# Attention's head phase: loop bodies of eight groups in an inner loop, where they were of sixteen

## The chip, the cores and the metric

One core of one Trainium2 chip runs the whole program. The metric is the device time of one execution in microseconds (us). Matmuls, reductions and elementwise work run on TensorE (PE, with its weight loads as PEld), VectorE (DVE), ScalarE (ACT) and GpSimd (POOL); SyncE (SP) issues plain DMAs. Each engine has a sequencer of its own that reads one stream of instructions, waits on semaphores, works on registers and branches.

## The reference

Four graph networks follow each other on 12,500 nodes of 64 features, each with a residual and a layernorm: SAGE convolutions, three rounds of normalised propagation, two hops of relational attention, and an edge MLP. The change touches the attention alone. Its core, for 200,000 edges:

```python
def _agg(entity_emb, relation_emb, W, head, tail, edge_type):
    n = entity_emb.shape[0]
    a_input = jnp.concatenate([entity_emb[head], entity_emb[tail]], axis=-1)
    e = jnp.sum(a_input @ W * relation_emb[edge_type], axis=-1)
    e = jax.nn.leaky_relu(e, LEAKY_SLOPE)
    m = jax.ops.segment_max(e, head, num_segments=n)
    ex = jnp.exp(e - m[head])
    denom = jax.ops.segment_sum(ex, head, num_segments=n)
    alpha = ex / denom[head]
    agg_emb = jax.ops.segment_sum(entity_emb[tail] * alpha[:, None], head, num_segments=n)
    return agg_emb + entity_emb
for _ in range(N_HOPS):
    ent = _agg(ent, relation_emb, W, head, tail, edge_type)
    ent = _l2_normalize(ent)
    entity_res_emb = RES_LAMBDA * entity_res_emb + ent
```

## The kernel before, in words

Edges are sorted by node and laid out in `NG` = 544 groups. A group is 128 partitions of `C` = 4 edges each, and all its edges have heads in one block of 128 nodes. `attention_pass(hop)`, called once per hop, is the head phase. It walks over the 544 groups and adds each group's weighted messages to the accumulator of its block, with a running minimum (`low`) that stands for the segment's maximum. `QG` = 136 is the number of quads of groups.

All five engines run a written-out software pipeline over the groups. There is no scheduler: the order is that of the code, and semaphores (`q["..."]`, one count per group or quad) tie the engines together. For group t the steps are these.

- SyncE loads the one-hot matrices `OH_a` of a quad (L1324), two buffers.
- ScalarE copies the quad's indices to `gidx` (`stage`, L1342), three quads ahead. It copies the edge types of eight groups as float to `relf_a` (`types`, L1345), two buffers. It writes the mask from the one-hots into `Va` (L1352), copies the turned weights from PSUM to `SW` (L1359), and takes two exponentials: of the scores (L1370) and of the factor (L1375).
- GpSimd waits for a quad's indices and gathers its far messages into one of four buffers `Ma[u]` by four indirect DMAs (L1332), which count in the semaphore `s_ag[u]`.
- TensorE, in its `step(t)`: `score_rows(t-2)` spreads scores over rows (L1392), `weighted_sum(t-4)` multiplies the weights with the far messages in `Ma` (L1411), `turn_weights(t-3)` transposes the weights (L1401), and `near_part(t)` gives the near part of the score (L1423). The last writes one PSUM bank, and so waits for VectorE's selection of the group before.
- VectorE, in its `step(t)`: `select(t+4)` picks the value of each edge's type out of that bank (L1448, four instructions, each with an accumulator read), `add(t)` adds to the accumulator (L1502), `add_far(t+4)` adds the far part from `Ma` (L1459, waits on `s_ag` once per quad), `masked(t+3)` (L1469), `leaky(t+4)` (L1476), `descent(t+2)` (L1484) and `lowest(t+3)` (L1492).

The helper `schedule(eng, n, unroll, lead, extra, step)` writes the first `unroll` groups out, then a loop (`Fori`, whose branch and register steps carry line 92) with a body of `unroll` groups, then the rest written out. VectorE, TensorE and ScalarE use `unroll` = 16 here. The numbers of buffers that `step` needs (`Ma[u // 4]`, four buffers of a quad each) are Python constants of the body, which is why a body has 16 groups: four quads. `block_of` (L899) loads the block numbers of eight groups into registers, once per eight groups on VectorE and on TensorE.

Each engine has other loops before and after. VectorE's in the counts pass (`gather_pass` with `counts=True`, its one-hots are L1029) is named below. "First pass" and "second pass" are `attention_pass` of hop 0 and hop 1.

## Time and profile before

| | us |
|---|---|
| median of 3 runs | 17117.7 (17109.35 to 17128.87) |
| the profiled execution, its own time | 17117.8 |
| its span in the profile | 17115.6 |
| VectorE busy | 12224.2 (71%) |
| TensorE busy | 11759.2 (69%) |
| ScalarE busy | 6594.9 (39%) |
| GpSimd busy | 6134.4 (36%) |

The profile is of one execution. The page gives each engine's busy time, the costliest groups of instructions and the DMA queues. The trace behind it can be asked for a stretch of time, a line of the kernel, the waits and the timeline. In a group of instructions the idle time just before them stands behind a bar, with what released them. "Issue" there means that the engine waited for nothing that the profile shows. An engine's name with a q (DVEq) is its sequencer: register steps (ALU_OP, FUSED_REGOPS), branches (COMPARE_BRANCH) and loads of registers. They are not counted as busy. The queues named "instruction" carry the engines' own code. Head phases run from about 11290 to 12850 us and from about 13605 to 15265 us of the span.

### The profile page before, as it was taken

The numbers are of one execution on the slowest core, as the hardware profiler recorded it, in microseconds if no ns is written. First come the engines' busy times: TensorE is split into PE (matmuls) and PEld (weight loads), VectorE is DVE, ScalarE is ACT, GpSimd is POOL, SyncE is SP. The second block draws the span as 40 slices with busy tenths as digits, with TensorE's granted clock in tenths as the row PEclk, the third lists the DMA queues.
The fourth block names the chain that finished last, engine by engine and source line by source line (L and its number), as shares of the span: only waits on it lengthen the run. The fifth ranks groups of instructions, "written<-read, shape, count | busy, mean of one in ns | idle before, by whom it ended". The sixth has DMA issues, their size and how long they took to land. (4 is left out here: it accounts for less than half of the span.)

```text
span 17115.6 us, 361104 instructions
## 1 busy us (share of the span) xinstructions
PE 11759.2 (69%) x80912; PEld 9128.9 (53%) x80913; DVE 12224.2 (71%) x55073; ACT 6594.9 (39%) x16986; POOL 6134.4 (36%) x6549
## 2 busy tenths in 40 slices
PE   2677773266567547656655754888887888868998
PEld 2566663234544334433433433877777766756665
DVE  5766664367867876787787787778786777775666
ACT  0122220054046016205404600766665655644444
POOL 0577776603711730470271173233331233310000
PEclk9655555576578567657756755999998989978999
DMA  4011113576555557664554453843335633322222
GB/s 194 19 27 27 27 27 108 149 274 238 154 126 181 156 114 272 199 149 145 168 156 133 175 156 88 252 141 94 93 92 160 204 87 88 87 62 60 73 72 64
DMA packets 1294270, 2178.65 MB, mean 127 GB/s; under 512 B 169896, under 2 KB 945006, under 8 KB 1293550
## 3 DMA queue, kind: packets, MB, share of 16 engines
q1 hardware_dynamic: 999918, 1423.27, 24.8%
q0 software_dynamic: 293888, 751.22, 17.8%
q14 instruction: 421, 3.45, 0.1%
q8 instruction: 43, 0.70, 0.0%
HBM read 1193.72 MB, written 980.15 MB: 127 GB/s over the span
## 5 line engine op out<-in xcount | busy, mean ns | idle before, releaser
L1011 POOL DMA_INDIRECT work<-msg,gidx x2720 | 2624.2, 965 | 4511.9 <-ACT gidx L1000 3780.7
L1077 PE MATMUL ps<-work,za 128*128 128x192 bf16 x10880 | 1815.9, 343 | 1806.1 <-DVE za L1029 1091.3
L958 DVE TENSOR_SCALAR work<-ps,iota_p 128x512 bf16<-128x512 f32 x2720 | 1986.9, 749 | 1016.4 <-PE ps L905 988.2
L968 ACT CAST work<-ps 128x768 bf16<-128x768 f32 x2720 | 2111.4, 800 | 1072.4 <-PE ps L944 1031.6
L1077 PEld LDWEIGHTS ps<-work,za 128*128 128x128 bf16 x10880 | 1267.2, 130 | 2207.5 <-DVE za L1029 1216.8
L944 PE MATMUL ps<-za,work 128*128 x10880 | 1749.0, 297 | 624.8 <-DVE work L958 518.0
L1029 DVE TENSOR_SCALAR za<-iota,za 128x128 bf16<-128x128 bf16 x10880 | 2145.9, 286 | 33.3 <-ACT za L1003 33.3
L944 PEld LDWEIGHTS ps<-za,work 128*128 128x128 bf16 x10880 | 1089.7, 115 | 1511.7 <-issue 1383.6
L1332 POOL DMA_INDIRECT work<-msg,gidx x1088 | 1028.2, 945 | 2207.7 <-ACT gidx L1342 1940.3
L568 POOL DMA_INDIRECT rec_a<-work x1568 | 1557.7, 993 | 506.9 <-issue 476.5
L1448 DVE SCALAR_TENSOR_TENSOR work<-work,ps 128x96 f32<-128x96 f32 x4352 | 1110.6, 311 | 640.3 <-issue 355.8
L1045 DVE TENSOR_REDUCE work<-ps 128x64 f32<-128x192 f32 x2720 | 961.6, 354 | 575.6 <-PE ps L1077 467.8
L1411 PE MATMUL ps<-work,za 128*128 128x65 f32 x8704 | 1232.6, 287 | 29.0 <-ACT za L1359 3.1
L1411 PEld LDWEIGHTS ps<-work,za 128*128 128x128 f32 x8704 | 1132.3, 203 | 183.6 <-ACT za L1359 168.5
L1208 PE MATMUL ps<-za,work 128*128 x8704 | 1032.0, 278 | 156.8 <-ACT work L1189 154.2
L1208 PEld LDWEIGHTS ps<-za,work 128*128 128x128 f32 x8704 | 994.4, 192 | 194.4 <-issue 193.6
L1253 DVE SCALAR_TENSOR_TENSOR work<-iota_n,work 128x32 f32<-128x32 f32 x4352 | 850.9, 255 | 323.0 <-ACT work L1235 287.0
L437 DVE SCALAR_TENSOR_TENSOR work<-ps,work,za 128x128 f32<-128x128 f32 (+1 forms) x1568 | 561.4, 415 | 585.3 <-PE ps L524 585.2
L1359 ACT COPY za<-ps 128x512 f32<-128x512 f32 x1088 | 637.6, 586 | 862.1 <-PE ps L1401 859.4
L905 PE MATMUL ps<-rows_b,ident 68*128 68x512 bf16 x1632 | 807.2, 496 | 234.9 <-PEq L174 217.6
L1370 ACT ACTIVATE za<-za,work 128x512 f32<-128x512 f32 x1088 | 778.3, 715 | 333.9 <-DVE work L1492 333.9
L541 PE MATMUL ps<-work 98*128 98x98 f32 x3136 | 888.9, 439 | 0.0
(285 smaller groups left out, 23341.9 us busy)
## 6 DMA issues: line engine op xcount, KB each, us to landing
msg<-work SPq DMA_DIRECT2D x1360, 384.0 KB, 2.4
work<-oh_kept_b SPq DMA_DIRECT2D x408, 512.0 KB, 4.3
msg<-work SPq DMA_DIRECT2D x544, 264.0 KB, 3.5
za<-oh_kept_a SPq DMA_DIRECT2D x272, 512.0 KB, 3.9
oh_kept_a<-work SPq DMA_DIRECT2D x272, 256.0 KB, 2.5
oh_kept_b<-work SPq DMA_DIRECT2D x272, 256.0 KB, 2.5
work<-msg,gidx POOLq DMA_INDIRECT x3808
rec_a<-nodes SPq DMA_DIRECT2D x68, 576.0 KB, 16.4
```

Of the source, the lines that this page charges most:

```text
L568: pool.indirect_dma_start(rec_a[:, :], bass.IndirectOffsetOnAxis(nidx[f][:, k:k + 1], 0), stage[f][:, k * RW:(k + 1) * RW], None).then_inc ...
L944: last = nc.tensor.matmul(to, oht(u)[:, j * P:(j + 1) * P], T3[:, bass.ds(blk[0][u], 1), :], start=True, stop=True)
L958: nc.vector.tensor_scalar(oht(u), row_bank[u % 4], iota_p[:], None, ALU.is_equal).then_inc(q["oht"], 1)
L968: nc.scalar.copy(EV[u // 2][:, (u % 2) * C * W3:(u % 2 + 1) * C * W3].rearrange("p (h w) -> p h w", h=2), ps2[1 + u % 2][:].rearrange("p ( ...
L1011: pool.indirect_dma_start(M[u][:, k * C * W3:(k + 1) * C * W3], None, msg3[:, :], bass.IndirectOffsetOnAxis(gidx[u][:, k:k + 1], 0)).then_ ...
L1029: last = nc.vector.tensor_scalar(S[u % 4][:, j * P:(j + 1) * P], iota16[:, :], locf[u // 4][:, k:k + 1], None, ALU.is_equal)
L1045: nc.vector.tensor_reduce(part_sum[u % 2], ps[4 + u % 4][:, 0:W3].rearrange("p (s w) -> p w s", w=D), AX, ALU.add).then_inc(q["sum"], 1)
L1077: last = nc.tensor.matmul(ps[4 + u % 4][:, 0:W3], S[u % 4][:, j * P:(j + 1) * P], m[:, j * W3:(j + 1) * W3], start=(j == 0), stop=(j == C ...
L1208: last = nc.tensor.matmul(ps[2 + u % 4][:, j * 98:(j + 1) * 98], OHT_x[u % 4][:, j * P:(j + 1) * P], T98[:, bass.ds(blk[0][u], 1), :], sta ...
L1332: pool.indirect_dma_start(Ma[u][:, k * C * WA:(k + 1) * C * WA], None, msg[WA][:, :], bass.IndirectOffsetOnAxis(gidx[u][:, k:k + 1], 0)).t ...
L1411: last = nc.tensor.matmul(ps[6 + u % 2][:, 0:D + 1], SW[u % 2][:, j * P:(j + 1) * P], m[:, j * WA:j * WA + D + 1], start=(j == 0), stop=(j ...
L1448: nc.vector.scalar_tensor_tensor(out=junk_a[u % 2][:, j * 3 * REL:(j + 1) * 3 * REL], in0=iota3, scalar=relf_a[u // 8][:, (u % 8) * C + j: ...
```

## The change

`schedule_halves` takes the place of `schedule` for TensorE and VectorE in the head phase. It has the same 16 groups written out in front and the same number of loop trips of 16 groups, but the trip is now an inner loop of two halves with a body of eight groups. The half h (0 or 1) is a register in the body, so the buffer of `Ma` is found by a register too: `slot` gives its number, and `MaV` is a view of the four buffers with the buffer as a dimension. The edge types are now kept in two buffers of four groups instead of eight, so ScalarE makes `types` copies twice as often, six groups ahead. VectorE can't name one of four semaphores `s_ag` by a register, so GpSimd waits for the gathers of each quad to land and counts them in one new semaphore, `mg`, for which VectorE waits.

```diff
+def schedule_halves(eng, n, lead, extra, step):
+
+    for t in range(16):
+        step(t, t % 8, t // 8, t // 8 % 2)
+    loops = (n - lead) // 16 - 1
+    with eng.Fori(0, loops, 1) as i:
+        with eng.Fori(0, 2, 1) as h:
+            for u in range(8):
+                step(i * 16 + h * 8 + (16 + u), u, i * 2 + h + 2, h)
+    for t in range(16 * (loops + 1), n + extra):
+        step(t, t % 8, t // 8, t // 8 % 2)
+
+
+def slot(t, k, u, h):
+
+    if static(t):
+        return (t + k) // 4 % 4
+    n = (u + k) // 4
+    return {-1: h * -2 + 3, 0: h * 2, 1: h * 2 + 1, 2: h * -2 + 2}[n]
...
-        relf_a = [lay.take(8 * C) for _ in range(2)]
+        relf_a = [lay.take(4 * C) for _ in range(2)]
+        MaV = work_sb[:, 0:16 * C * WA].rearrange("p (f g j w) -> p f g j w", f=4, g=4, j=C)
...
+                        pool.wait_ge(s_ag[u], d0 + 64 * (turn + 1))
+                        pool.sem_inc(q["mg"], 1)
                     schedule(pool, QG, 4, 0, 0, step)
-                    for f in range(4):
-                        pool.wait_ge(s_ag[f], d0 + 64 * (QG // 4))
...
-                        if u % 8 == 4 and there(t + 4, NG):
-                            act.wait_ge(q["sel"], C * (b0 + t - 4))
-                            types(turn * 2 + u // 8 + 1, (u // 8 + 1) % 2)
+                        if u % 4 == 2 and there(t + 6, NG):
+                            act.wait_ge(q["sel"], C * (b0 + t + 2))
+                            types(turn * 4 + (u + 6) // 4, (u + 6) // 4 % 2)
...
                         for j in range(C):
                             last = nc.tensor.matmul(ps[6 + u % 2][:, 0:D + 1], SW[u % 2][:, j * P:(j + 1) * P],
-                                                    m[:, j * WA:j * WA + D + 1], start=(j == 0), stop=(j == C - 1))
+                                                    MaV[:, bass.ds(f, 1), u % 4, j, 0:D + 1], start=(j == 0), stop=(j == C - 1))
...
-                    schedule(pe, NG, 16, 0, 4, step)
+                    schedule_halves(pe, NG, 0, 4, step)
...
-                            dve.wait_ge(s_ag[u // 4], d0 + 64 * (turn + 1))
+                            dve.wait_ge(q["mg"], i0 + turn * 2 + u // 4 + 1)
                         dve.wait_ge(q["sel"], C * (b0 + t + 1))
-                        m = Ma[u // 4][:, (u % 4) * C * WA:(u % 4 + 1) * C * WA]
                         nc.vector.scalar_tensor_tensor(
-                            out=x4[u % 2], in0=pe4[u % 2], scalar=-1.0,
-                            in1=m.rearrange("p (j w) -> p j w", w=WA)[:, :, WA - 1], op0=ALU.mult, op1=ALU.subtract
+                            out=x4[u % 2].unsqueeze(1), in0=pe4[u % 2].unsqueeze(1), scalar=-1.0,
+                            in1=MaV[:, bass.ds(f, 1), u % 4, :, WA - 1], op0=ALU.mult, op1=ALU.subtract
                             ).then_inc(q["xf"], 1)
...
-                    schedule(dve, NG, 16, 4, 0, step)
+                    schedule_halves(dve, NG, 4, 0, step)
```

In the built program the changed lines stand 21 to 22 further down (L1448 before is L1470 after, L1411 is L1433). Names in the rows below: `work` holds `Ma` and the small tiles, `ps` is PSUM, `za` the masks, weights and accumulator, and what stands in brackets are the semaphores waited for.

VectorE, the last group of the loop's body in the first pass, before:

```order
L1446 REGISTER_ALU
L1448 SCALAR_TENSOR_TENSOR work<-work,ps 128x96 [waits s_a_p]
L1448 SCALAR_TENSOR_TENSOR work<-work,ps 128x96 x3
L1502 ISA [waits s_a_acc,s_a_out,s_a_fac]
L1502 SCALAR_TENSOR_TENSOR za<-za,work,ps 128x65
L1457 REGISTER_ALU
L1459 SCALAR_TENSOR_TENSOR work<-work 128x4 [waits s_a_sel]
```

and its end, where the body's only branch goes back 16 groups:

```order
L1492 REGISTER_ALU [waits s_a_ex,s_a_v]
L1492 SCALAR_TENSOR_TENSOR work<-work,fresh 128x1
L92 REGISTER_ALU
L92 COMPARE_AND_BRANCH
L1448 SCALAR_TENSOR_TENSOR work<-work,ps 128x96 [waits s_a_p]
```

The same group now:

```order
L1468 REGISTER_ALU
L1470 SCALAR_TENSOR_TENSOR work<-work,ps 128x96 [waits s_a_p]
L1470 SCALAR_TENSOR_TENSOR work<-work,ps 128x96 x3
L1523 ISA [waits s_a_acc,s_a_out,s_a_fac]
L1523 SCALAR_TENSOR_TENSOR za<-za,work,ps 128x65
L1479 REGISTER_ALU
L1480 ISA [waits s_a_sel]
L1480 SCALAR_TENSOR_TENSOR work<-work 128x4
```

and its end:

```order
L1513 REGISTER_ALU [waits s_a_ex,s_a_v]
L1513 SCALAR_TENSOR_TENSOR work<-work,fresh 128x1
L109 REGISTER_ALU
L109 COMPARE_AND_BRANCH
L108 REGISTER_ALU
L108 COMPARE_AND_BRANCH
L1470 SCALAR_TENSOR_TENSOR work<-work,ps 128x96 [waits s_a_p,s_a_rf]
```

A register step (ISA) has come in front of `add_far`'s instruction and has taken its wait. The first branch (L109) goes back eight groups, the second (L108) back to the start of the inner loop. Counted with every wait and register step, VectorE's body had 333 instructions in the first pass and 335 in the second; the inner body has 177 and 179.

TensorE, `score_rows` and `weighted_sum` of an ordinary group in the loop, before:

```order
L1392 MATMUL ps<-ident,work 128x128 [waits s_a_v,s_a_l]
L1392 MATMUL ps<-ident,work 128x128 x3
L1411 MATMUL ps<-work,za 128x65 [waits s_a_acc,s_a_sw]
L1411 MATMUL ps<-work,za 128x65 x3
L1401 MATMUL ps<-ident,za 128x128 [waits s_a_sw,s_a_ex]
```

and now:

```order
L1415 MATMUL ps<-ident,work 128x128 [waits s_a_v,s_a_l]
L1415 MATMUL ps<-ident,work 128x128 x3
L1433 ISA [waits s_a_acc,s_a_sw]
L1433 MATMUL ps<-work,za 128x65
L1433 ISA
L1433 MATMUL ps<-work,za 128x65
L1433 ISA
L1433 MATMUL ps<-work,za 128x65
L1433 ISA
L1433 MATMUL ps<-work,za 128x65
L1424 MATMUL ps<-ident,za 128x128 [waits s_a_sw,s_a_ex]
```

Each matmul of `weighted_sum` has a register step of its own in front, and the first of the four has taken the waits. TensorE's body had 346 instructions before lowering and has 207 for half the groups.

## Rows read from the trace of the kernel before

**Rows 1.** Line 92 on VectorE, both passes: count, ns min/median/max, first and last start.

```profile
L92 DVEq COMPARE_BRANCH  x32: 60/68/74, 11383.3 to 12817.0; - x32
...
L92 DVEq COMPARE_BRANCH  x32: 60/68/68, 13695.1 to 15230.2; - x32
```

**Rows 2.** Timeline, a loop end of pass one: start us, us, instruction [idle before <-releaser].

```profile
11802.00 0.32 DVE L1448 SCALAR_TENSOR_TENSOR work<-work,ps 128x96 f32<-128x96 f32 x1 [4.09 <-issue]
...
11803.17 0.34 PE L1423 MATMUL ps<-nodes,za 128*128 x4 [2.84 <-DVE work L1448]
...
11804.65 1.12 PE L1392 MATMUL ps<-ident,work 128*128 128x128 f32 x4 [1.15 <-DVE work L1476]
...
11804.93 0.72 ACT L1370 ACTIVATE za<-za,work 128x512 f32<-128x512 f32 x1 [3.37 <-DVE work L1492]
```

**Rows 3.** Timeline, a loop end of pass two.

```profile
14046.92 0.32 DVE L1448 SCALAR_TENSOR_TENSOR work<-work,ps 128x96 f32<-128x96 f32 x1 [4.72 <-issue]
...
14049.39 0.31 DVE L1448 SCALAR_TENSOR_TENSOR work<-work,ps 128x96 f32<-128x96 f32 x1 [1.91 <-issue]
...
14052.25 0.72 ACT L1370 ACTIVATE za<-za,work 128x512 f32<-128x512 f32 x1 [6.42 <-DVE work L1492]
```

**Rows 4.** Timeline of ScalarE between two loop ends, pass one.

```profile
11871.96 0.59 ACT L1359 COPY za<-ps 128x512 f32<-128x512 f32 x1 [0.66 <-PE ps L1401]
...
11872.98 0.18 ACT L1342 COPY gidx<-idx_a 128x4 int32 x1
...
11874.53 0.59 ACT L1359 COPY za<-ps 128x512 f32<-128x512 f32 x1 [0.66 <-PE ps L1401]
...
11875.54 0.21 ACT L1345 CAST work<-rel_a 128x32 f32 x1
...
11877.12 0.59 ACT L1359 COPY za<-ps 128x512 f32<-128x512 f32 x1 [0.66 <-PE ps L1401]
...
11889.77 0.59 ACT L1359 COPY za<-ps 128x512 f32<-128x512 f32 x1 [0.65 <-issue]
...
11892.24 0.59 ACT L1359 COPY za<-ps 128x512 f32<-128x512 f32 x1 [0.65 <-PE ps L1401]
```

**Rows 5.** Instruction groups, pass one: busy us, mean ns | idle us before them <-releasers.

```profile
L1448 DVE SCALAR_TENSOR_TENSOR work<-work,ps 128x96 f32<-128x96 f32 x1954 | 497.2, 311 | 251.6 <-issue 130.6 <-PE ps L1423 112.5
```

**Rows 6.** DMA queues over one loop trip, pass one, pass two: packets, MB, share.

```profile
q14 instruction: 5, 0.04, 0.3%
...
q14 instruction: 6, 0.05, 0.3%
```

**Rows 7.** VectorE in the counts pass: line 92, then an instruction group.

```profile
L92 DVEq COMPARE_BRANCH  x30: 56/56/56, 4177.4 to 4788.7; - x30
L92 DVEq FUSED_REGOPS  x30: 85/85/85, 4177.7 to 4789.0; - x30
...
L1029 DVE TENSOR_SCALAR za<-iota,za 128x128 bf16<-128x128 bf16 x1939 | 373.1, 285 | 0.0
```

**Rows 8.** Windows: us; busy PE, PEld, DVE, ACT, POOL; PEclk; DMA share; GB/s.

```profile
11383.00:12817.00 1434.00, 1229.58 (x9926) 1056.97 (x9925) 1146.11 (x7445) 923.12 (x2170) 468.64 (x496) 0.92 0.35 93
13695.00:15230.00 1535.00, 1233.69 (x9921) 1058.28 (x9919) 1155.02 (x7440) 923.11 (x2170) 468.77 (x496) 0.90 0.32 87
```

**Rows 9.** TensorE in pass one: two rows of the timeline, then one of line 1423.

```profile
11819.50 1.10 PE L1411 MATMUL ps<-work,za 128*128 128x65 f32 x8
...
11820.64 0.42 PEld L1401 LDWEIGHTS ps<-ident,za 128*128 128x128 f32 x4 [0.17 <-ACT za L1370]
...
L1423 PEldq FUSED_REGOPS  x15: 46/46/46, 11852.0 to 11889.2; - x15
```

**Rows 10.** GpSimd's line 1332 in pass one: its gathers and its waits.

```profile
L1332 POOL DMA_INDIRECT work<-msg,gidx x487: 940/946/955, 11389.1 to 12796.9; - x163
...
  ACT gidx L1342: 828.6, 121
```

**Rows 11.** The page's DMA issues: count, KB each, median us from issue to landing.

```profile
za<-oh_kept_a SPq DMA_DIRECT2D x272, 512.0 KB, 3.9
```

30

More of the change, by code:

```diff
@@ L1293, in build @@
         FLOOR = 1.0e29
-        q_a = {n: sem("s_a_" + n) for n in ("ix", "mask", "rf", "p", "sel", "xf", "l", "lb", "v", "low", "step",
+        q_a = {n: sem("s_a_" + n) for n in ("ix", "mg", "mask", "rf", "p", "sel", "xf", "l", "lb", "v", "low", "step",
                                             "ex", "fac", "wt", "sw", "out", "acc", "go")}
@@ L1305, in attention_pass @@
         def attention_pass(hop):
-            o, b0, i0, r0, d0 = "a", hop * NG, hop * QG, hop * NR, hop * (QG // 4) * 64
+            o, b0, i0, d0 = "a", hop * NG, hop * QG, hop * (QG // 4) * 64
             l0 = hop * (QG // 2) * 16
@@ L1378, in _ @@
                     types(0, 0)
+                    types(1, 1)
                     mask(0, 0, 0)
@@ L1512, in step @@
                         if there(t + 4, NG):
-                            add_far(t + 4, u4, turn + (u + 4) // 16)
+                            add_far(t + 4, u4, turn + (u + 4) // 8, slot(t, 4, u, h))
                         if there(t + 3, NG):
```

31 lines of the change are left out of this document (15 added, 16 removed).

## The prediction

> **What bounds the kernel now.** I read the page first, for the stretches in which attention's head phase runs, then the waits and the timeline of VectorE there, then the branches and the instruction DMAs. A "trip" below is one run of VectorE's 16-group loop body.
>
> The phase runs twice, once per hop. VectorE's loop branches 32 times in each pass, over 1433.7 us in the first and 1535.1 us in the second [rows 1]. That is 31 intervals of 46.25 and 49.52 us a trip, or 2.89 and 3.10 us a group.
>
> What a group needs without disturbance stands in ScalarE's timeline [rows 4]. Its copy of the turned weights (L1359) starts every 2.47 us (11889.77 to 11892.24). When a `stage` copy (L1342) lies between, the distance is 2.57 us, and with a `types` cast (L1345) 2.59 us. The reader is to see a ring of two engines: TensorE's turn (L1401) waits 0.17 us for ScalarE's exponential [rows 9], and ScalarE's copy waits 0.66 us for that turn. VectorE has a little room: 1146.11 us busy over 31 x 16 = 496 groups [rows 8] is 2.31 us a group. So 16 groups should take 16 x 2.47 + 4 x 0.10 + 2 x 0.12 = 40.16 us. The loop takes 6.1 us more in the first pass and 9.4 us more in the second.
>
> The timeline at a loop's end shows the missing time. In the first pass VectorE stands idle 4.09 us on "issue" before the first L1448 behind the branch. It waits for no one. TensorE's near part then comes 2.84 us late, its next transposes 1.15 us, and take 1.12 us for the four, ScalarE's exponential 3.37 us [rows 2]. In the second pass there are two such stops, 4.72 and 1.91 us, and the exponential is 6.42 us late [rows 3]. Over the whole first loop "issue" holds 130.6 us of VectorE's time before L1448 [rows 5]. The granted clock over the two loops is 0.92 and 0.90 [rows 8].
>
> The stop is the engine's code being fetched again. The queue named instruction moves 5 packets in a trip of the first pass and 6 in one of the second [rows 6] of 8 KB each. Between two branches the trace of VectorE has 397 records in the first pass and 399 in the second (counted in the trace, sequencer's included). The loop of the counts pass has 207. There the branch starts at 4177.4 and the register step behind it at 4177.7, and L1029, the first instruction of the body, has 0.0 us of idle time over 1939 instructions [rows 7]; the trace has no instruction packet in that stretch. All other VectorE loops have 180 records or fewer, and none has a gap over 0.28 us behind its branch. TensorE's own loop, with 730 records, shows no gap either.
>
> In the first pass the packets that come while VectorE runs fall near records 85, 219 and 341 behind the branch, in the second near 8, 143 and 270, so a packet holds some 128 instructions. A trip of the first pass then touches four such blocks and prefetches a fifth. The counts loop touches three and prefetches a fourth, without a fetch per trip. So three blocks stay and four don't.
>
> **The change part by part.**
>
> *VectorE's body.* 333 instructions in the built program become 177 (335 become 179 in the second pass). L1448's form leaves a second record for each of its four per group, so 397 becomes 177 + 32 = 209 and 399 becomes 211. The outer loop adds 3 in front and 2 behind. 216 instructions can touch three blocks at most, as the counts loop's 207 do, which pay nothing. I take the stops and their echo on TensorE and ScalarE as gone, and a trip of 16 groups as 40.16 us. Lower bound: 16 x 2.47 = 39.52 us, the ring with nothing between. Upper bound: a stop stays, which is a rival.
>
> *Edges.* There are two inner branches and an outer one per 16 groups instead of one. A branch and the register step behind it lie 0.3 us apart in the sequencer [rows 7], and the engine had work queued over it. The outer edge adds a count, a branch, two moves and a jump, some 0.5 us as an estimate from that distance (five steps at a third of it each). VectorE's room of 2.47 - 2.31 = 0.16 us a group covers most. I take 0.25 us per 16 groups, between 0 and 1.1 (all of it bare). [...]
>
> *ScalarE's `types`.* Four casts per 16 groups instead of two, each in the ring: +2 x 0.12 = 0.24 us [rows 4]. The casts are half as wide, so 0.20 would also do. The new wait on `sel` is for selections that VectorE makes ahead of the `low` which the next exponential waits for anyway: 0.
>
> *GpSimd.* It now waits for each four gathers to land, then counts. Four gathers take 4 x 0.95 us and three steps of 0.3 us, about 4.7 us, per four groups (9.9 us), and the engine waited 828.6 us for indices, 6.8 us each time [rows 10]. The nearest landing time is 3.9 us, of the one-hot tiles [rows 11]; with it a round is some 8.7 us of 9.9. A gather is issued eight groups, some 20 us, ahead of its use. Cost 0; if this cover were gone, VectorE would wait at `add_far`.
>
> *Register steps on VectorE.* One more in front of `add_far`, which now takes the wait on `sel`. The step before the engine's start costs about 0.05 us where nothing is queued: 2.36 us a group, still under 2.47. Cost 0, upper bound 0.05 x 16 = 0.8 us.
>
> *Register steps on TensorE.* Four more per group, one ahead of each matmul of `weighted_sum`. One takes 46 ns [rows 9]. The engine takes 1.10 us for the eight passes that these four matmuls make, 0.27 us a matmul [rows 9], so only the first step delays anything. The 0.17 us that the turn behind them waits for ScalarE cover one step. Cost 0. Upper bound: four in a row at up to twice 46 ns, 0.37 us, less the 0.17, is 0.20 us a group.
>
> *Outside the loops*, 32 groups a pass: some eight more casts per pass and one more at the start, 1 to 2 us in all, and the same unrolled code.
>
> **Sum.** 40.16 + 0.25 + 0.24 = 40.65 us per 16 groups. First pass 31 x (46.25 - 40.65) = 174 us, second 31 x (49.52 - 40.65) = 275 us, less 1: 448 us. The profiled execution took 17117.8 us, the runs' median is 17117.7. Forecast **16670 us**.
>
> **Rivals.**
>
> *A: the register steps reach the ring.* If TensorE's queue takes the four steps in a row, or slows matmuls addressed by a register, up to 0.20 us a group come on the ring, 200 us over the 992 groups: 16670 to 16870. For it: TensorE's slack is only 0.17 us. Against it: `near_part` (L1423) has had such a step all along, and its four matmuls, addressed by a register, take 0.34 us together [rows 2]. It decides once the delay passes 0.17 us.
>
> *B: the stop stays at every branch (slower).* The place is VectorE's branches, now 63 taken per pass instead of 31. If a body over three blocks misses too, a stop with its echo costs what it does now, 63 x (6.1 + 9.4) = 977 us against 480 before: 17118 + 497 + 9 = about 17620. It beats the gain once more than half of the branches stop. Against it: the counts loop, three blocks, 0.0 us [rows 7]. [...]
>
> *C: one pass keeps a stop* by where its code falls in the blocks: 31 x 6.1 = 190 us or 63 x 6.1 = 384 us come back, 16860 to 17050. Against it: 216 instructions cannot touch four blocks.
>
> *D: the change does not shrink the body.* The built program excludes it (177 against 333).
>
> **Numbers.** Forecast 0.84, A 0.10, B 0.03, C 0.03. The low end takes trips of 39.52: 31 x (46.25 + 49.52 - 79.04) = 519, so 16599. The high end adds 0.8 us per trip for VectorE's edges and 0.06 us a group for TensorE's steps, 50 + 60, so 16780: it takes in half of A. About 0.2% (34 us) is what a measurement can tell from no change. Faster 0.96 (forecast, A and C), same 0.01, slower 0.03 (B).
>
> **What would show it.** Right: no idle on "issue" over 0.5 us before the select behind a branch; no instruction packets in the loops; L1359's successor every 2.47 us through the edges; two inner trips in 40.4 to 41 us in both passes alike, and a clock above 0.92 there. Wrong in a step: a distance over 2.5 us in every group (A), stops of 4 us at each inner branch (B) or in one pass (C), GpSimd's gathers ending waits of VectorE.

## The result and the profile after

| | before | after |
|---|---|---|
| median of the runs, us | 17123.3 (17109.35 to 17136.21, 4 runs) | 16814.5 (16804.68 to 16828.65, 4 runs) |
| ratio, 95% interval | | 0.982 (0.9803 to 0.9837) |
| profiled execution, us | 17117.8 | 16804.7, span 16802.9 |

The change is faster by 309 us. The forecast was 448 us, 16670, with a range to 16780: the direction was right, the size was not, and 16814 lies outside the range.

The windows of the two loops after (columns as in [rows 8]):

```profile
11380.00:12700.00 1320.00, 1138.92 (x9855) 1010.99 (x9855) 1169.39 (x7393) 925.64 (x2218) 465.46 (x494) 0.98 0.37 99
13590.00:14900.00 1310.00, 1115.42 (x9789) 993.31 (x9789) 1165.50 (x7340) 919.56 (x2204) 461.13 (x488) 0.98 0.37 100
```

The granted clock of TensorE is 0.98 in both, against 0.92 and 0.90 [rows 8]. VectorE is busy 1169.39 of 1320 us (89%); it was busy 80% and 75% of the loops before. What a group takes of it has risen too: the first window holds 7393 / 15 = 493 groups (fifteen of its records make a group), 2.37 us each instead of 2.31.

The loop's steps on VectorE in the first pass, then the inner branch in the second; the columns are those of [rows 1]. L108 is the outer loop, L109 the inner one:

```profile
L108 DVEq COMPARE_BRANCH  x32: 43/63/63, 11382.6 to 12710.9; - x32
...
L109 DVEq FUSED_REGOPS  x64: 182/182/182, 11341.0 to 12690.3; - x64
...
L109 DVEq COMPARE_BRANCH  x64: 50/53/63, 11361.6 to 12710.8; - x64
...
L109 DVEq COMPARE_BRANCH  x64: 50/53/63, 13569.8 to 14917.4; - x64
```

There are 63 intervals of eight groups: (12710.8 - 11361.6) / 63 = 21.42 us and (14917.4 - 13569.8) / 63 = 21.39 us, so 42.83 and 42.78 us per 16 groups, alike in both passes, where the forecast said 40.65. Each half also has a register step of 182 ns (FUSED_REGOPS). The excess is 2.18 and 2.13 us, times 31 in each pass 134 us of the 139 missing. The miss lies in the trip, not at the ends.

The DMA queues between 11400 and 12700 us, in place of [rows 6], are only these two:

```profile
q0 software_dynamic: 23273, 65.57, 21.4%
q1 hardware_dynamic: 17424, 63.45, 15.6%
```

The queue named instruction does not appear: no code is fetched in the loop. The page counts 78 of its packets on VectorE's queue in the whole run; the page of before had 421. That part of the forecast came true in full.

Two groups of VectorE's instructions between 11380 and 12600 us (columns as in [rows 5]):

```profile
L1470 DVE SCALAR_TENSOR_TENSOR work<-work,ps 128x96 f32<-128x96 f32 x1821 | 461.4, 308 | 93.0 <-PE ps L1445 48.5 <-ACT work L1367 25.2 <-issue 19.3
...
L1480 DVE SCALAR_TENSOR_TENSOR work<-work 128x4 f32<-128x4 f32 x455 | 75.3, 165 | 1.4
```

L1448 of before is L1470 now. Its idle time on "issue" has fallen from 130.6 us [rows 5] to 19.3. The 48.5 us on TensorE are waits for the near part. Below, a "plain" group is one with neither a branch nor a load of block numbers in it; the inner edge is the step from one half to the next (branch L109 alone), the outer edge the one with both branches. The timeline of VectorE over a plain group and the start of the next, then over an inner edge, then over an outer one (the second record of a select and the READ records left out):

```profile
11900.93 0.27 DVE L1523 SCALAR_TENSOR_TENSOR za<-za,work,ps 128x65 f32 x1
11901.17 0.17 DVE L1480 SCALAR_TENSOR_TENSOR work<-work 128x4 f32<-128x4 f32 x1
11901.40 0.69 DVE L1490 CUSTOM_DVE_ANT_0 za<-ps,za 128x512 f32<-128x512 f32 x1
...
11902.02 0.16 DVE L1497 SCALAR_TENSOR_TENSOR work<-work 128x4 f32<-128x4 f32 x1
...
11903.53 0.31 DVE L1470 SCALAR_TENSOR_TENSOR work<-work,ps 128x96 f32<-128x96 f32 x1 [1.05 <-PE ps L1445]
...
11919.32 0.32 DVE L1470 SCALAR_TENSOR_TENSOR work<-work,ps 128x96 f32<-128x96 f32 x1 [0.62 <-issue]
...
11920.63 0.28 DVE L1523 SCALAR_TENSOR_TENSOR za<-za,work,ps 128x65 f32 x1 [0.28 <-issue]
11920.92 0.17 DVE L1480 SCALAR_TENSOR_TENSOR work<-work 128x4 f32<-128x4 f32 x1
11921.22 0.69 DVE L1490 CUSTOM_DVE_ANT_0 za<-ps,za 128x512 f32<-128x512 f32 x1
...
11940.48 0.32 DVE L1470 SCALAR_TENSOR_TENSOR work<-work,ps 128x96 f32<-128x96 f32 x1 [0.93 <-ACT work L1367]
...
11941.79 0.28 DVE L1523 SCALAR_TENSOR_TENSOR za<-za,work,ps 128x65 f32 x1 [0.28 <-issue]
```

In the plain group `add` (L1523) starts at 11900.93, `add_far` (L1480) 0.24 us later, `masked` (L1490) 0.23 us after that. No idle time is printed, since such gaps are small, but the experiments show that they are most of what was lost. At the inner edge VectorE idles 0.62 us on "issue" and 0.28 more before `add`, where its load of block numbers stands; at the outer edge 0.93 and 0.28. The 0.93 is put down to ScalarE's `types`, which the trace shows done about 10 us earlier, so I count it to the edge as well.

The 1.05 us before the last L1470 of the plain group have another cause. The granted clock in the 82 us before that wait and in the wait (columns as in [rows 8]):

```profile
11818.30:11900.00 81.70, 69.97 (x622) 61.69 (x621) 73.41 (x466) 58.79 (x142) 27.64 (x30) 1.00 0.36 102
11900.20:11903.50 3.30, 3.30 (x20) 3.23 (x19) 2.21 (x15) 1.02 (x3) 2.45 (x3) 0.50 0.21 54
```

The granted clock falls from 1.00 to 0.50 for 3.4 us, and TensorE's near part comes late by it. In the trace this happens in 15 of the 31 trips of the first loop and in 13 of the second. Each time TensorE had just stood idle 1.0 to 1.3 us before its score rows (L1415), waiting for VectorE, which had passed one of its edges 3.5 to 4.1 us before. Most such idle stretches bring no fall: 17 of the 63 in the first pass do, and 13 of the 64 in the second. A trip without a fall takes 41.98 us in the first pass and 42.18 in the second, a trip with one about 1.45 us more, 46 us in all over both passes.

ScalarE's copy of the turned weights, in place of [rows 4], and GpSimd's waits, in place of [rows 10]:

```profile
11874.90 0.58 ACT L1381 COPY za<-ps 128x512 f32<-128x512 f32 x1 [0.66 <-PE ps L1424]
...
11877.48 0.58 ACT L1381 COPY za<-ps 128x512 f32<-128x512 f32 x1 [0.66 <-PE ps L1424]
...
11880.62 0.58 ACT L1381 COPY za<-ps 128x512 f32<-128x512 f32 x1 [0.88 <-PE ps L1424]
...
11883.09 0.58 ACT L1381 COPY za<-ps 128x512 f32<-128x512 f32 x1 [0.66 <-PE ps L1424]
...
L1354 POOL DMA_INDIRECT work<-msg,gidx x494: 940/946/955, 11379.3 to 12699.7; - x165
...
  ACT gidx L1364: 696.0, 116
...
  DMA work<-msg,gidx: 37.0, 7
```

Between edges the copy still comes every 2.47 us (11880.62 to 11883.09), but 3.14 us pass once (11877.48 to 11880.62). GpSimd waited 37.0 us for its gathers to land, in seven places, and 696.0 us for indices.

### The profile page after: what moved, and what is told of

The parts are those of the page before. It is cut to its first block and busy times, and to the rows that moved or that the text cites. A ratio compares the mean times of both kernels' runs of the same rounds, so it can differ in the third digit from the quotient of the medians.

```text
span 16802.9 us, 367996 instructions
## 1 busy us (share of the span) xinstructions
PE 11599.6 (69%) x80912; PEld 9067.4 (54%) x80913; DVE 12287.8 (73%) x55073; ACT 6608.6 (39%) x17122; POOL 6129.0 (36%) x6549
## 5 line engine op out<-in xcount | busy, mean ns | idle before, releaser
L1470 DVE SCALAR_TENSOR_TENSOR work<-work,ps 128x96 f32<-128x96 f32 x4352 | 1102.6, 308 | 218.9 <-PE ps L1445 122.9
L1433 PE MATMUL ps<-work,za 128*128 (+1 forms) x8704 | 1159.0, 277 | 7.7 <-ACT za L1381 4.1
L1433 PEld LDWEIGHTS ps<-work,za 128*128 128x128 f32 x8704 | 1085.6, 196 | 65.5 <-issue 39.2
L1415 PE MATMUL ps<-ident,work 128*128 128x128 f32 x4352 | 715.4, 288 | 324.0 <-DVE work L1497 305.5
```

The source lines that it names most:

```text
L1433: last = nc.tensor.matmul(ps[6 + u % 2][:, 0:D + 1], SW[u % 2][:, j * P:(j + 1) * P], MaV[:, bass.ds(f, 1), u % 4, j, 0:D + 1], start=(j = ...
L1470: nc.vector.scalar_tensor_tensor(out=junk_a[u % 2][:, j * 3 * REL:(j + 1) * 3 * REL], in0=iota3, scalar=relf_a[u // 4][:, (u % 4) * C + j: ...
```

## The experiments

e10_body_a and e11_body_b were run once, for their traces; each of the others has the median of four to ten runs beside that of the kernel before on the same chip. Since the kernel before itself gave 17119 to 17153 us on these chips, ratios are compared, not times.

**What makes a group 2.38 us: e1, e2, e3, e4**

e1_far_static takes the register's address out of `add_far`. It leaves out the far part of the scores.

```diff
-    in1=MaV[:, bass.ds(f, 1), u % 4, :, WA - 1], op0=ALU.mult, op1=ALU.subtract
+    in1=iota3[:, 0:C].unsqueeze(1), op0=ALU.mult, op1=ALU.subtract
```

> VectorE's step add_far reads its far part at a fixed place (four constants of the types' table) in place of a slot given by a register, so its register step goes; the wait for GpSimd's count stays. The far part of the scores is left out. Theory 1 (that register step, which holds the wait for select's results, costs 0.14 to 0.15 us a group and not 0.05, and makes VectorE the bound): the plain group falls from 2.38 to 2.24 us, the trip of 16 groups from 42.8 to about 40.6, and the time by 62 x 2.2 + some 20 groups at the ends = about 140 us, to 16675. Rival 2 (TensorE's four register steps a group): no change, 16815, with VectorE waiting for TensorE in place of the step. Rival 3 (the two inner and one outer loop edge): 16815 less 50 at most, the plain group 2.38 still or 2.24 with longer edges.

Measured: 16716.3 us, ratio 0.9765 (0.9749 to 0.9781). The inner branch on VectorE, first and second pass:

```profile
L109 DVEq COMPARE_BRANCH  x64: 50/53/63, 11344.2 to 12643.8; - x64
...
L109 DVEq COMPARE_BRANCH  x64: 50/53/74, 13498.6 to 14794.4; - x64
```

20.63 and 20.57 us per eight groups, 41.26 and 41.14 per 16: 1.6 us less than after the change, 31 x (1.57 + 1.64) = 99 us. That is theory 1, with two thirds of what it expected. The clock has a share in it: it falls in three trips of the first pass here and in one of the second, where it fell in 15 and 13. The trips without a fall take 41.12 and 41.10 us against 41.98 and 42.18, so about 60 of the 99 us are the register step's own and about 40 are falls of the clock that went with it.

e2_pe16 gives TensorE back its body of sixteen groups.

```diff
-    MaV[:, bass.ds(f, 1), u % 4, j, 0:D + 1], start=(j == 0), stop=(j == C - 1))
+    m[:, j * WA:j * WA + D + 1], start=(j == 0), stop=(j == C - 1))
...
-    schedule_halves(pe, NG, 0, 4, step)
+    schedule(pe, NG, 16, 0, 4, step)
```

> VectorE as in the changed kernel; TensorE goes back to bodies of sixteen groups with fixed addresses in weighted_sum. Theory 1 (VectorE's register step): the plain group stays at 2.38 us; only what TensorE adds at the edges goes, so 16815 to 16765. Rival 2 (TensorE's register steps are the loss): the trip falls from 42.8 to about 40.7 us and the time to 16685. If TensorE's own instruction fetch came back (1.1 us once in a trip, as before the change), it would show in the trace and cost up to 62 x 1.1 = 68 us: 16880.

Measured: 16798.9 us, 0.9812 (0.9796 to 0.9828). The interval overlaps that of the change (0.9803 to 0.9837): TensorE's four register steps and its edges are worth about 16 us by the medians, which the intervals can't tell from nothing. The plain group on VectorE stays at 2.38 us. The 1.1 us that the expectation calls TensorE's own instruction fetch are not one: in the loops of the kernel before, VectorE's queue q14 is the only instruction queue that moves packets, in those of e2_pe16 none does, and TensorE's stop of that length waits for VectorE (1.15 us in [rows 2]).

e3_late moves `add_far` behind `masked`.

```diff
-                        if there(t + 4, NG):
-                            add_far(t + 4, u4, turn + (u + 4) // 8, slot(t, 4, u, h))
                         if there(t + 3, NG):
                             masked(t + 3, u3)
                         if there(t + 4, NG):
+                            add_far(t + 4, u4, turn + (u + 4) // 8, slot(t, 4, u, h))
                             leaky(t + 4, u4)
```

> The changed kernel with VectorE's add_far put behind masked, so that its register step runs while the 0.69 us instruction of masked is at work. Theory 1a (the step costs because it waits for select's results with nothing else running): the plain group falls to 2.24 to 2.30 us and the time to 16680 to 16740. Theory 1b (the step takes VectorE's own time wherever it stands): no change, 16815. Rival 2 (TensorE's steps) and rival 3 (edges): no change, or slower by up to 30 us, since leaky and with it the next score rows start 0.1 us later in the chain.

Measured: 16844.7 us, 0.9834 (0.9817 to 0.985), no gain. Read alone it speaks for theory 1b, an instruction that costs 0.14 us wherever it stands. The timeline of VectorE over a plain group says otherwise:

```profile
11904.08 0.28 DVE L1523 SCALAR_TENSOR_TENSOR za<-za,work,ps 128x65 f32 x1
11904.27 0.68 DVE L1490 CUSTOM_DVE_ANT_0 za<-ps,za 128x512 f32<-128x512 f32 x1
...
11904.89 0.16 DVE L1480 SCALAR_TENSOR_TENSOR work<-work 128x4 f32<-128x4 f32 x1
11905.08 0.16 DVE L1497 SCALAR_TENSOR_TENSOR work<-work 128x4 f32<-128x4 f32 x1
11905.18 0.22 DVE L1505 SCALAR_TENSOR_TENSOR work<-work,fresh 128x1 f32<-128x1 f32 x1
```

`masked` now starts 0.19 us behind `add` and `add_far` 0.62 behind `masked`: nothing is lost in front of `add_far` any more. The loss has moved behind it: `leaky` (L1497), which reads what `add_far` writes, starts 0.19 us after `add_far` does, and `descent` (L1505) 0.10 after that. e6 below puts another instruction between the two.

e4_cols does without a register in `add_far` and leaves nothing out: ScalarE copies the far column of a quad to a small buffer at a fixed address. TensorE has its body of sixteen again, and GpSimd's count is gone.

```diff
+                    def far(t, u, turn):
+                        act.wait_ge(s_ag[u // 4], d0 + 64 * (turn + 1))
+                        if there(t - 8, NG):
+                            act.wait_ge(q["xf"], b0 + t - 4)
+                        nc.scalar.copy(farc[u // 4 % 2].rearrange("p (g j) -> p g j", j=C),
+                                       MaV[:, u // 4, :, :, WA - 1]).then_inc(q["mg"], 1)
...
+                        if u % 4 == 3 and there(t + 5, NG):
+                            far(t + 5, (u + 5) % 16, turn + (u + 5) // 16)
...
-    in1=MaV[:, bass.ds(f, 1), u % 4, :, WA - 1], op0=ALU.mult, op1=ALU.subtract
+    in1=farc[u // 4][:, (u % 4) * C:(u % 4 + 1) * C].unsqueeze(1), op0=ALU.mult, op1=ALU.subtract
```

> VectorE in bodies of eight groups with no register step in add_far: ScalarE copies the far column of four groups at a time (once its gathers have landed) to one of two small buffers, which add_far reads at fixed addresses; TensorE in bodies of sixteen with fixed addresses; GpSimd no longer counts. The result is the reference's. Theory 1: plain group 2.24 us, trip 40.3 to 40.7, time 16660 to 16690. Rival 2 gives the same here; rival 3 (edges of VectorE's loop) gives a trip of 42.0 or more, 16765 or more. A stall of ScalarE for a gather that lands late would show as idle time of its copy, 0.2 us of work x 4 a trip otherwise hidden.

Measured: 16718.1 us, 0.9763 (0.9747 to 0.978). The inner branch in the first pass:

```profile
L109 DVEq COMPARE_BRANCH  x64: 50/53/63, 11361.5 to 12652.8; - x64
```

20.50 us per eight groups, 40.99 per 16. Theory 1 holds, and the plain group is 2.24 us; the clock falls in no trip of either pass. But 40.3 to 40.7 was expected for the 16: 0.3 us more remain, which e5 takes up. The first 16 groups of a pass take 44.6 and 45.6 us, against 41.6 and 41.1 in e1_far_static; ScalarE waits there for two quads of gathers before its first step.

**What is left: e5, e6, e12**

e5_cols8 gives VectorE one loop over eight groups, and moves the second far copy behind ScalarE's first step.

```diff
-                    schedule_halves(dve, NG, 4, 0, step)
+                    schedule(dve, NG, 8, 4, 0, step)
```

> As e4_cols, but VectorE's loop is one loop over eight groups (66 trips, no inner loop), and ScalarE's second far copy is issued one group later, so that it holds up nothing at the start. Theory (what is left of the miss after the register step lies at the loop's edges): in e4_cols the group after the outer edge took 3.87 us and the one after the inner edge 3.42 us; with one edge of the inner kind per eight groups two take 3.42, so 16 groups take 40.97 - 0.45 = 40.5 us and both passes 31 x 2 x 0.45 = 28 us less; the start of each pass (44.6 and 45.6 us for the first 16 groups, against 41.6 and 41.1 in e1_far_static) gives back up to 3 us a pass: 16718 - 28 - 6 = 16685. Rival (the 3.87 comes from the load of block numbers and not from the edge): no change in the trip, 16712.

Measured: 16689.7 us, 0.9735 (0.9712 to 0.9758), the fastest version of all, 2.65% under the kernel before and 0.9% under the change by the ratios. Its branch, first pass:

```profile
L92 DVEq COMPARE_BRANCH  x66: 50/56/74, 11354.0 to 12669.5; - x66
```

(12669.5 - 11354.0) / 65 = 20.24 us per eight groups, 40.48 per 16, as expected. The group with an edge in it takes 3.20 us in the first pass; it took 3.87 (outer) and 3.42 (inner) in e4_cols (medians over the trips, from one `lowest` to the next). Of this gain of 0.89 us 0.51 arrives in the trip (40.99 to 40.48); the rest VectorE had made up before. So nesting the loop costs 0.5 us per 16 groups.

e6_late2 is e3_late with one instruction between `add_far` and `leaky`.

```diff
                         if there(t + 3, NG):
                             masked(t + 3, u3)
                         if there(t + 4, NG):
                             add_far(t + 4, u4, turn + (u + 4) // 8, slot(t, 4, u, h))
-                            leaky(t + 4, u4)
                         if there(t + 2, NG):
                             descent(t + 2, u2)
+                        if there(t + 4, NG):
+                            leaky(t + 4, u4)
```

> The changed kernel with the order masked, add_far, descent, leaky, lowest on VectorE: as e3_late, but one instruction stands between add_far and leaky, which reads what add_far writes. Theory 1b (an instruction whose address comes from a register takes 0.14 us of VectorE more, wherever it stands): plain group 2.38 us, time 16815 to 16845. Rival (in e3_late the register step itself was hidden by masked, and the 0.12 us came from leaky waiting for add_far's result: it began 0.195 us behind add_far there and 0.075 us behind masked's end before): plain group 2.24 to 2.30 us, time 16720 to 16760.

Measured: 16748.1 us, 0.9769 (0.9749 to 0.9789). The rival was right. The timeline over a plain group:

```profile
11900.46 0.28 DVE L1523 SCALAR_TENSOR_TENSOR za<-za,work,ps 128x65 f32 x1
11900.65 0.68 DVE L1490 CUSTOM_DVE_ANT_0 za<-ps,za 128x512 f32<-128x512 f32 x1
...
11901.26 0.16 DVE L1480 SCALAR_TENSOR_TENSOR work<-work 128x4 f32<-128x4 f32 x1
11901.34 0.21 DVE L1505 SCALAR_TENSOR_TENSOR work<-work,fresh 128x1 f32<-128x1 f32 x1
11901.47 0.15 DVE L1497 SCALAR_TENSOR_TENSOR work<-work 128x4 f32<-128x4 f32 x1
11901.64 0.22 DVE L1513 SCALAR_TENSOR_TENSOR work<-work,fresh 128x1 f32<-128x1 f32 x1
11901.77 0.31 DVE L1470 SCALAR_TENSOR_TENSOR work<-work,ps 128x96 f32<-128x96 f32 x1
```

Four kernels side by side, medians over 176 to 190 plain groups of the first pass, from the start of the named instruction to that of the next, us (the four selects ahead of them take 0.94 in all four):

| | add | add_far | masked | leaky | descent | lowest | group |
|---|---|---|---|---|---|---|---|
| after the change | 0.24 | 0.21 | 0.62 | 0.08 | 0.15 | 0.14 | 2.37 |
| e1_far_static | 0.20 | 0.12 | 0.62 | 0.08 | 0.15 | 0.14 | 2.24 |
| e3_late | 0.20 | 0.20 | 0.61 | 0.10 | 0.21 | 0.14 | 2.38 |
| e6_late2 | 0.20 | 0.08 | 0.61 | 0.17 | 0.13 | 0.14 | 2.26 |

With the register's address `add` and `add_far` together take 0.14 us more than without. Behind the long `masked`, and with its reader one place further on, the same instruction costs 0.02. So the price is not that of the instruction. It is paid where a register step, and the wait for the selects' results that it holds, follow a short instruction (`add`, 0.28 us), and not where `masked` gives the sequencer 0.61 us. Which of the two it is, the step or the wait, stays open: e6_late2 takes both from their place at once, and in e1_far_static, where the step is gone, `add_far`'s own instruction holds the wait and pays nothing for it.

e12_blk16 asks whether TensorE's load of block numbers is what VectorE still waits for.

```diff
-                        if u % 8 == 0:
-                            blk[0] = block_of(mybir.EngineType.PE, o, t, 8)
+                        if u == 0:
+                            blk[0] = block_of(mybir.EngineType.PE, o, t, 16)
```

> e5_cols8 with one load of sixteen block numbers a trip on TensorE in place of two loads of eight. In e5_cols8 VectorE waits 77.0 us of 1100 for near_part's matmuls, and TensorE stands 0.7 and 0.5 us at near_part once in eight groups with nothing to wait for (37.5 + 24.7 us). Theory (those waits are the load of the block numbers): half of them go, up to 31 x 2 x 1 = 60 us, but VectorE's own body takes 2.24 x 16 + edges, so some 20 to 40 us of it arrive: 16650 to 16670. Rival (the load takes longer with its number of registers, or VectorE's edge stands at the same place): no change, 16690.

Measured: 16709.2 us, 0.976 (0.9738 to 0.9782), no gain over e5_cols8. Groups of instructions of 1100 us of the first pass:

```profile
L1484 DVE SCALAR_TENSOR_TENSOR work<-work,ps 128x96 f32<-128x96 f32 x1719 | 437.7, 311 | 92.5 <-PE ps L1459 86.4
...
L1459 PE MATMUL ps<-nodes,za 128*128 x1720 | 143.7, 206 | 26.7 <-issue 26.7
```

VectorE's idle time before L1484 on TensorE is 86.4 us where e5_cols8 had 77.0 (the rows of that kernel for the same stretch), and TensorE's on "issue" before the near part 26.7 where it had 24.7. So TensorE stands about as long for one load of sixteen as for two of eight; the load itself takes 1106 ns and 592 ns (medians). The group that has it takes 3.69 us (median), the two of e5_cols8 3.06 and 3.19, and 16 groups take 40.96 us instead of 40.48. My theory that half of it would go was wrong.

**One part at a time on the kernel before: e7, e8, e9**

e7_pe_alone changes TensorE's part only (its loops as in the change's diff).

> The kernel before with TensorE alone in the form of the change (bodies of eight groups in an inner loop, weighted_sum's slot from a register). VectorE keeps its body of sixteen groups and its stops. Prediction's theory (TensorE's register steps cost nothing while VectorE is the bound, and TensorE's own stop of 1.1 us was hidden): 17126, within 20. Rival A (TensorE's register steps reach the ring): slower by up to 62 x 16 x 0.20 us = 200. By e2_pe16, which gave back 16 us in the changed kernel: slower by 0 to 16.

Measured: 17160.6 us against 17153.3, 1.0006 (0.9996 to 1.0016). TensorE's register steps cost nothing to be seen where VectorE's stops bound the trip. (The 1.1 us are, as said under e2_pe16, no stop of TensorE's own.)

e8_side makes the two side parts only, types by quads and GpSimd's count.

> The kernel before with the two side parts of the change alone: types cast for four groups at a time in place of eight, and GpSimd waiting for its gathers and counting them, with VectorE waiting for that count. Both bodies keep sixteen groups. Prediction: 0.24 us a trip for the casts and nothing for GpSimd, so 17126 + 15, within 20 of it. Rival (GpSimd's wait for the landing delays the next gather, so that data come late): 1 us or more a trip, 17190 or more, with VectorE's add_far idle behind the count.

Measured: 17062.7 us against 17153.3, 0.9947 (0.9931 to 0.9964): faster by 91 us, which neither theory had. The branches of both passes and the instruction packets over each loop:

```profile
L92 DVEq COMPARE_BRANCH  x32: 60/68/74, 11426.2 to 12865.9; - x32
...
L92 DVEq COMPARE_BRANCH  x32: 60/68/74, 13747.1 to 15193.0; - x32
...
q14 instruction: 155, 1.27, 0.3%
...
q14 instruction: 155, 1.27, 0.3%
```

The first pass is what the forecast's terms for the casts and for GpSimd say: (12865.9 - 11426.2) / 31 = 46.44 us a trip against 46.25, 0.19 where 0.24 was forecast. The second fell from 49.52 [rows 1] to 46.6 us, and its 155 packets are five a trip where it had six [rows 6].

e9_pad8 tests the cause without either part: 16 fulfilled waits, which build eight instructions, ahead of the second pass's loop.

```diff
                     for t in range(-4, 0):
                         step(t, t % 16, -1)
+                    for _ in range(16 * hop):
+                        dve.wait_ge(q["ix"], 1)
```

> The kernel before, with 16 waits that are long fulfilled put ahead of VectorE's loop of the second pass: eight more instructions, once in the whole run. Nothing else differs. Theory (e8_side gained 90 us in its second pass because its additions moved the loop's 399 instructions from five blocks of 128 into four, so that a trip fetched 5 packets in place of 6): the second pass falls from 49.3 to 46.5 us a trip with 5 packets, the time by 31 x 2.8 = 87 us, 17153 - 87 = 17066. Rival (the types cast by four groups, or GpSimd's count, made e8_side faster): no change here, 17153 within 20.

Measured: 17025.7 us against 17119.2, 0.9945 (0.9927 to 0.9963). The same rows of the second pass:

```profile
L92 DVEq COMPARE_BRANCH  x32: 60/68/68, 13697.0 to 15140.9; - x32
...
q14 instruction: 154, 1.26, 0.3%
```

Five packets a trip (154) and (15140.9 - 13697.0) / 31 = 46.58 us. The records behind the branch at which the packets start (counted in the trace, medians over the trips) are 0, 8, 134, 262 and 392; in the kernel before they are 0, 0, 5, 11, 143 and 270. So the starts lie some 128 records apart, and the eight instructions have moved them eight or nine records, from 143 and 270 to 134 and 262. The next start of before would lie at 270 + 128 = 398 of its 399 records (an estimate from that distance), and a packet does come there, 1.6 us behind the branch. With it four starts fall in the body of before and three in this one: five blocks of code and four. Eight instructions that do nothing made the kernel before 94 us faster, by where they put the code behind them.

**How long a body may be: e10, e11**

Both are e5_cols8 with waits that are long fulfilled at the end of each group, 24 and 40 of them (12 and 20 instructions, two waits in each).

```diff
                             lowest(t + 3, u3)
+                        for _ in range(24):
+                            dve.wait_ge(q["ix"], 1)
```

> e5_cols8 with twelve more instructions a group on VectorE that do nothing (waits long fulfilled): a body of about 297 records in place of 201. Theory of the prediction (a body in at most three blocks of 128 is held, one that reaches into a fourth is fetched anew in every trip): 297 lies in three blocks from 87 of 128 places and in four from the others, so each of the two passes shows either no packet in the loop and 0.2 us behind the branch, or about 5 packets a trip and a stop of 4 us. Rival (more than four blocks are held, and the stops before came with something else of the sixteen-group body): no packets in either. The twelve cost by themselves 96 x 0.02 to 0.06 us a trip where VectorE is the bound.

> The same with twenty more instructions a group: a body of about 361 records. Theory: it lies in four blocks from 104 of 128 places, so about 5 packets a trip and a stop of some 4 us behind the branch, in both passes most likely: with 66 trips a pass in place of 31, 2 x 66 x 4 = 530 us at most, less what the cover of the other engines' lead gives back, beside the cost of the waits themselves. Rival as in e10_body_a: no packets, only the waits' own cost.

Measured, one run each: 17773.1 and 19174.9 us. VectorE's branch and its queue of instruction packets, first pass of e10_body_a, then of e11_body_b:

```profile
L92 DVEq COMPARE_BRANCH  x64: 56/56/56, 11411.0 to 13189.0; - x64
...
q14 instruction: 1, 0.01, 0.0%
```

```profile
L92 DVEq COMPARE_BRANCH  x63: 68/68/68, 11418.3 to 13870.9; - x63
...
q14 instruction: 315, 2.58, 0.4%
```

With 297 records a trip (299 in the second pass) one packet falls in 64 trips, and the first record behind the branch comes 0.22 to 0.28 us later. With 361 and 363 there are 315 packets in 63 trips, five each, and 2.7 to 3.0 us of stop in both passes. The boundary of the prediction, three blocks, is borne out on both sides. Where a body lies in the blocks can be counted in the trace: ahead of the loops of e10_body_a and e11_body_b, in code that runs in order, a packet starts every 119 to 135 records, and in its first trip a body that is then held still has its own. The starts (medians over the trips, where not of the first trip alone):

| kernel, loop | records | a packet starts at record | blocks | packets a trip |
|---|---|---|---|---|
| before, counts | 207 | 3, 136 (first trip) | 3 | 0 |
| e10_body_a, first pass | 297 | 111, 242 (first trip) | 3 | 0 |
| e10_body_a, second pass | 299 | 113, 246 (first trip) | 3 | 0 |
| e11_body_b, first pass | 361 | 12, 153, 271 | 4 | 5 |
| e11_body_b, second pass | 363 | 53, 176, 305 | 4 | 5 |
| before, first pass | 397 | 87, 220, 340 | 4 | 5 |
| e9_pad8, second pass | 399 | 134, 262, 392 | 4 | 5 |
| before, second pass | 399 | 11, 143, 270, 398 (estimated) | 5 | 6 |

The packets of the stop itself, at records 0 and 5 to 8, are left out of the third column. So is one at record 81 of the first trip of e10_body_a's second pass, and the 0 of that kernel has exceptions: one packet in two of 65 trips of the first pass and in one of the second. In the five rows from e11_body_b on a trip moves one packet more than it has blocks. A packet there comes ahead of the use of its code: in the first pass of before VectorE's idle times over 0.4 us stand at records 2, 56, 105 and 300, none at the packets of 87, 220 and 340. In the counts loop no packet follows the one at record 136 of the first trip until 121 records behind the last branch, although its third block ends 136 + 128 - 207 = 57 records behind it, and all idle time over 0.15 us in those 121 records is put down to TensorE: there the fourth block was held too.

The price of such an instruction was taken too low. The plain group takes 3.37 us in e10_body_a and 4.15 in e11_body_b (medians), so each of the eight more costs 0.098 us, not 0.02 to 0.06. (Against e5_cols8 the trip shows less, (28.2 - 20.24) / 96 = 0.083 us each, since the first of them fill room that VectorE had there.) That accounts for 64 x 0.098 = 6.3 us of the 11.3 between the trips of the two kernels (28.2 and 39.5 us). Another 4.5 us lie in the group behind the branch, which takes 9.65 us against 4.38. Its timeline in one trip of e11_body_b:

```profile
12015.17 0.31 DVE L1484 SCALAR_TENSOR_TENSOR work<-work,ps 128x96 f32<-128x96 f32 x1 [4.82 <-ACT gidx L1365]
...
12017.32 0.32 DVE L1484 SCALAR_TENSOR_TENSOR work<-work,ps 128x96 f32<-128x96 f32 x1 [1.35 <-issue]
```

The first select stands behind the stop and behind the waits ahead of it (the releaser printed is not what it waited for), and before the fourth there is a second stop of 1.35 us. The last 0.5 us lie in two later groups of 4.5 us.

## Why the prediction missed, by its own steps

- *The stop is code fetched again; three blocks stay, four don't.* Right. e10_body_a (three blocks, no packets) and e11_body_b (four, five packets a trip) put it on both sides of the boundary, e8_side and e9_pad8 show one block more or less in a trip, 2.9 us. VectorE's packets move 8 KB (five of them are 0.04 MB in [rows 6]) and start 128 records apart (134 and 262 in e9_pad8), and eight instructions of padding change their count by one.
- *The body.* 209 records from inner branch to inner branch in the first pass and 211 in the second, as forecast (213 and 215 where the outer steps lie between), no packet in the loops, rivals B, C and D out.
- *Edges, 0.25 us per 16 groups.* Mis-sized. Going from two nested loops to one gave 0.5 us per 16 groups (e4_cols to e5_cols8). The count of the steps was right and each of them is short (`COMPARE_BRANCH` 50 to 63 ns), but the prediction took the engine to have work queued over a branch, and it stands bare for 0.62 us at an inner edge and 0.93 at an outer one.
- *ScalarE's casts, 0.24 us.* Right: 0.19 in e8_side's first pass.
- *GpSimd, nothing.* Right: in e8_side it cost nothing to be seen beside the casts (the 0.3 us a step are the 0.30 us on "issue" between its gathers in the trace of before), and in the changed kernel `add_far` never idles behind the count.
- *The register step on VectorE, nothing, 0.8 us per 16 groups at most.* **This is the step that failed.** It cost 1.6 us per 16 groups (e1_far_static), 99 of the 139 us, some 60 of them by itself and some 40 by the falls of the clock that came with it. Its size was wrong: 0.14 us a group instead of 0.05. (No row showed the 0.05 for VectorE; it was an estimate, near the 46 ns of TensorE's step in [rows 9].) So was the argument, "2.36 us a group, still under 2.47". VectorE must not only keep pace with the ring, it must make up what it loses at each edge and each load. In the kernel before, a plain group behind a stop took it 2.24 us, so the twelve plain groups of a trip could give back 12 x 0.23 = 2.8 us. With 2.38 they give back 12 x 0.09 = 1.1. The other four now take 3.5 us more than the ring's 2.47 each: 3.92 (outer edge), 3.60 (inner edge) and 2.94 and 2.96 us (waits for the near part behind TensorE's loads), medians of the first pass. I had booked the same room twice: once as cover for the edges, once as cover for the register step. VectorE became the bound of the whole loop, which no rival of mine had. And as it never caught up, TensorE stood idle for it behind the edges, and the granted clock fell behind some of these stops. The falls stay in e2_pe16 and e3_late (in 18 and 28 of the 62 trips), where VectorE's group is as long; in e4_cols and e5_cols8, where it keeps up, the clock is 1.00 in the loops. Why some of the stops bring a fall and others don't was not tested.
- *TensorE's register steps, nothing.* Right as far as can be told: e7_pe_alone shows none and e2_pe16 about 16 us, within its uncertainty. The result lies within rival A's 16670 to 16870, but that is luck: its mechanism is not what happened.
- *The sum.* In the first pass 42.83 = 40.48 (e5_cols8) + 0.51 (nesting) + 0.13 (e4_cols to e1_far_static, trips without a fall of the clock) + 0.86 (register step) + 0.85 (the clock). The 0.13 holds TensorE's bodies, GpSimd's count and ScalarE's copies together and was not taken apart. The forecast's 40.65 had 0.25 of edges in it, so of the excess of 2.18 us 1.7 is the register step with its clock, about 0.3 the edges and 0.13 the rest. With step and nesting taken out the trip of the forecast is there: e5_cols8 has 40.48 us, and 16690 us in all.
- *The signs.* No packets in the loops, both passes alike and a clock above 0.92 came as said. Of the others three failed: VectorE idles more than 0.5 us on "issue" behind its branches (0.62 and 0.93), the copies of the turned weights are 3.14 us apart once, and two inner trips take 42.8 us.
- *The range.* It ended at 16780 because VectorE's own 0.8 us stood in it once, for the edges, and the bound of the register step was not added.

## What to carry to other kernels

A loop body on VectorE was free of fetch stops here with 299 trace records and stopped at each branch with 361; look for its 8 KB packets in the loop, since eight instructions ahead of it moved their number from six a trip to five (e9_pad8). Room under a ring's pace may be spent once: add the losses at edges and loads to the plain group before you compare with the pace, and ask how fast the engine catches up. Where a change buys a shorter body with a register's address, put that instruction behind a long one and keep its reader one place away, or let an engine with room copy what it needs to a fixed place. The order alone took the gain from 1.8% to 2.3% (e6_late2), the copy to 2.4% (e4_cols), and one flat loop on top of it to 2.65%. An engine that falls behind can cost more than its own time: TensorE idled for VectorE, and its clock fell in 28 of 62 trips.

## What the hardware showed that I had not expected

Eight do-nothing instructions ahead of a loop made the whole kernel 0.55% faster (e9_pad8). An instruction on VectorE that reads what the one before it writes starts 0.12 us later than an independent one in its place (`leaky` in e3_late, 0.20 against 0.08 in e6_late2), and the short ones behind it are 0.06 us later still. A load of sixteen block numbers on TensorE holds it up at the near part about as long as two loads of eight do together (1106 ns against twice 592, e12_blk16 and e5_cols8). And an instruction of nothing but fulfilled waits costs VectorE 0.10 us (e10_body_a against e11_body_b).
